# A graph network's edge loop: attribute split one round later, group sums turned first in a round

**Profile.** The page is one execution under the profiler, slowest core; times in us unless marked ns, Lnnn a source line. Parts: engine busy times, 40 slices in busy tenths (PEclk is TensorE's granted clock), DMA queues, the critical chain, the costliest instruction groups (busy, mean ns, idle before and its releaser), DMA issues.

```text
span 933.6 us, 14934 instructions
## 1 busy us (share of the span) xinstructions
PE 829.7 (89%) x5345; PEld 682.4 (73%) x5345; DVE 573.3 (61%) x983; ACT 322.3 (35%) x636; POOL 233.8 (25%) x237
## 2 busy tenths in 40 slices
PE   2999999999999999878787787788788989999995
PEld 1989999888888887766565666566566878878884
DVE  4889998262242445657877787877877431232487
ACT  2422122211131001425656656656656231111210
POOL 1000000000000000347555555555540000045353
PEclk9999999999999999999999999999999989999998
DMA  6101010001002120678767666666660101110243
GB/s 205 38 0 46 1 45 1 1 1 46 1 1 79 35 79 21 212 253 250 211 190 192 183 189 180 193 189 193 184 209 3 46 20 46 46 46 1 79 136 121
DMA packets 56579, 92.68 MB, mean 99 GB/s; under 512 B 6132, under 2 KB 27880, under 8 KB 56526
## 3 DMA queue, kind: packets, MB, share of 16 engines
q0 software_dynamic: 13360, 43.79, 16.2%
q1 hardware_dynamic: 37598, 37.82, 13.0%
q10 hardware_dynamic: 5568, 10.36, 3.2%
HBM read 81.53 MB, written 10.42 MB: 98 GB/s over the span
## 4 chain that ended last, share of the span: by engine, by line
PE 70%; issue 12%; DVE 10%; ACT 4%; DMA 1%; POOL 1%; DVEq 0%; SPq 0%; ACTq 0%; POOLq 0%
PE ps L1176 27%; PE ps L1209 12%; DVE m_lo L966 4%; PE ps L1317 3%; PE ps L1304 3%; PE ps L1318 3%; PE ps L1169 3%; PE ps L1250 3%; PE ps L1249 3%; PE ps L1305 3%; PE ps L1306 3%; PE ps L1390 2%; PE ps L1293 2%; DVE ps L958 2%; ACT eaT_hi L611 1%
## 5 line engine op out<-in xcount | busy, mean ns | idle before, releaser
L453 POOL DMA_INDIRECT gathered<-p_table,srcI x167 | 158.1, 947 | 131.8 <-DVE ps L958 86.1
L1209 PE MATMUL ps<-hot_dst,hot_src 128*128 128x128 f16 x1830 | 116.5, 222 | 4.4 <-DVE hot_src L849 4.4
L1209 PEld LDWEIGHTS ps<-hot_dst,hot_src 128*128 128x128 f16 x1830 | 105.6, 99 | 9.9 <-DVE hot_src L849 8.1
L440 POOL TENSOR_TENSOR xt<-x,h 128x512 f32<-128x512 f32 x10 | 13.2, 1324 | 384.2 <-ACT h L598 384.2
L1304 PE MATMUL ps<-W1b_hi,eaT_hi 128*128 128x512 f32 x167 | 73.1, 438 | 36.8 <-DVE m_lo L966 36.8
L958 DVE TENSOR_TENSOR ps<-ps,gathered 128x1024 f32<-128x1024 f32 x84 | 102.2, 1216 | 1.2 <-PE ps L1306 1.1
L966 DVE SCALAR_TENSOR_TENSOR m_lo<-ps,m_hi 128x1024 fp32r<-128x1024 f32 x84 | 101.3, 1207 | 0.0
L849 DVE TENSOR_SCALAR hot_src<-iota,srcF 128x1280 f16<-128x1280 f16 x183 | 100.1, 547 | 0.0
L1317 PE MATMUL ps<-m_hi,hot 128*128 128x512 f32 x167 | 67.0, 401 | 22.4 <-ACT Rtmp L637 21.5
L618 ACT ACTIVATE m_hi<-ps 128x1024 fp32r<-128x1024 f32 x84 | 84.6, 1007 | 3.9 <-DVE ps L958 3.9
L1250 PE MATMUL ps<-u_lo,AT_r 128*128 128x512 f32 x200 | 77.8, 389 | 0.0
(11 more groups left out here) (224 smaller groups left out, 1651.4 us busy)
## 6 DMA issues: line engine op xcount, KB each, us to landing
ea<-in_edge_attr SPq DMA_DIRECT2D x83, 128.0 KB, 3.7
stage<-in_L_gnn_W_hh SPq DMA_DIRECT2D x3, 1024.0 KB, 5.5
stage<-in_L_gnn_W_ih SPq DMA_DIRECT2D x3, 1024.0 KB, 5.3
gathered<-p_table,srcI POOLq DMA_INDIRECT x167, 3.7
h_stash<-h ACTq DMA_DIRECT2D x10, 256.0 KB, 4.2
p_table<-va ACTq DMA_DIRECT2D x10, 256.0 KB, 3.6
xh_stash<-xt SPq DMA_DIRECT2D x10, 256.0 KB, 8.2
te<-h_stash SPq DMA_DIRECT2D x10, 256.0 KB, 2.9
```

The source lines that it names most:

```text
L453: pool.indirect_dma_start(out=gathered[b][:, j * D:(j + 1) * D], out_offset=None, in_=p_table[:, :], in_offset=bass.IndirectOffsetOnAxis(a ...
L1209: pe.matmul(A[:, s * P:(s + 1) * P], hot_src[j][:, s * P:(s + 1) * P], hot_dst[j][:, :], start=False, stop=False)
```

**Old kernel.**

- time, median of 3: 935.74 us (935.25 to 937.28)
- profiled execution, its span: 936.03 us, 933.6 us
- TensorE busy: 829.7 us (89%)
- VectorE busy: 573.3 us (61%)
- ScalarE busy: 322.3 us (35%)
- GpSimd busy: 233.8 us (25%)
- 420 to 700 us (edge loop), 280 us: TensorE 223.12, VectorE 216.60, ScalarE 175.41, GpSimd 155.42 us busy
- 420 to 440 us: 17 instructions on GpSimd (gathers), DMA share 0.85
- 540 to 560 us: 12 instructions on GpSimd (gathers), DMA share 0.68

**Computes.**

```python
m_in = jnp.concatenate([h[src], edge_attr], axis=1)       # 512 + 128 wide
m = jax.nn.relu(m_in @ W1.T + b1) @ W2.T + b2
agg = jax.ops.segment_sum(m, dst, num_segments=h.shape[0])
...   # gates on agg and h, then x + batch norm
```

**Change tried.** The three engines' lists in the edge loop are put in another order. ScalarE and VectorE split a quad's attributes (`hi_of_edges`, `lo_of_edges`) in the even round after the odd round in which TensorE transposes them; before, they did so in that same odd round. On VectorE the split also comes last in its round. A group's sum is transposed at the start of an odd round of TensorE, where before it was at the end of the even round ahead of it, and VectorE adds it second in that odd round, after `add_gathered` and ahead of `lo_of_messages`. The wait of `transpose_edges` on `R_added` is adapted to that order. No instruction that computes is added or taken out.

```diff
--- before.py
+++ after.py
@@ -669,8 +669,8 @@
                 for n in range(NPAIR):
                     if n >= GP + 2 and (n - 2) % GP == 0:
                         take_window((n - 2) // GP - 1)
-                    if n % 2 and (n + 3) // 2 < NQUAD:
-                        hi_of_edges((n + 3) // 2)
+                    if n % 2 == 0 and 2 <= n // 2 + 1 < NQUAD:
+                        hi_of_edges(n // 2 + 1)
                     distances(n)
                     relu_messages(n)
                     one_hot(n)
@@ -1029,12 +1029,12 @@
                 lo_of_edges(1)
                 for n in range(NPAIR):
                     add_gathered(n, w)
+                    if n >= GP + 3 and (n - 3) % GP == 0:
+                        add_window((n - 3) // GP - 1, w)
                     if n:
                         lo_of_messages(n - 1)
-                    if n % 2 and (n + 3) // 2 < NQUAD:
-                        lo_of_edges((n + 3) // 2)
-                    if n >= GP + 2 and (n - 2) % GP == 0:
-                        add_window((n - 2) // GP - 1, w)
+                    if n % 2 == 0 and 2 <= n // 2 + 1 < NQUAD:
+                        lo_of_edges(n // 2 + 1)
                 lo_of_messages(NPAIR - 1)
                 add_window(NG - 1, w)
                 dve.wait_ge(S["R_all"], w + 1)
@@ -1284,7 +1284,7 @@
                     pe.wait_ge(ea_loaded[n % EB], 16 * (n // EB + 1))
                 if q >= 1:
                     pe.wait_ge(S["ea_lo"], q)
-                turned = (2 * q - 3 - 2) // GP
+                turned = (2 * q - 3 - 3) // GP
                 if turned > 0:
                     pe.wait_ge(S["R_added"], turned)
                 for n in pairs:
@@ -1360,14 +1360,14 @@
                 transpose_edges(1)
                 multiply_edges(0)
                 for n in range(NPAIR):
+                    if n >= GP + 3 and (n - 3) % GP == 0:
+                        turn_window((n - 3) // GP - 1)
                     if n + 1 < NPAIR:
                         multiply_edges(n + 1)
                     if n >= 2:
                         sum_messages(n - 2)
                     if n % 2 and (n + 3) // 2 < NQUAD:
                         transpose_edges((n + 3) // 2)
-                    if n >= GP + 2 and (n - 2) % GP == 0:
-                        turn_window((n - 2) // GP - 1)
                 sum_messages(NPAIR - 2)
                 sum_messages(NPAIR - 1)
                 turn_window(NG - 1)
```

**Predicted.** No engine was full in the edge loop; a ring of waits through three engines set its pace. Three quads fall from 20.97 to 16.4 us, 13 times, saving 59 us: 877 us, range 866 to 894 us.

**Outcome.** Faster: a run takes 7.2% less time than it did.

| | before | after |
|---|---|---|
| time, median | 936.19 us (935.25 to 937.28, 4 runs) | 869.12 us (867.08 to 870.33, 4 runs) |
| ratio | | 0.9281, 95% interval 0.9259 to 0.9303 |
| span of the profiled execution | 933.6 us | 868.5 us |
| first split to last group sum added | 420.24 to 714.58: 294.3 us | 420.92 to 649.90: 229.0 us |
| 440 to 640 us: VectorE, TensorE busy | 155.05, 158.12 of 200 us | 200.00, 200.00 of 200 us |

The kernel is 67.1 us faster by the medians. By the spans it is 65.1 us, and all of that lies in the edge loop (294.3 less 229.0 is 65.3 us). The work is the same: the page of after has as many instructions, and VectorE's busy time is about what it was (573.3 us before).

The account below looks back on a forecast made before the run.

Parts of the forecast that it names:

- The ring: Edge loop, odd round: waits through TensorE, ScalarE and VectorE, with the split among them, set 6.78 us from start to start.
- The inputs: After the change, ScalarE's rounding and VectorE's split, which waited 2.44 and a further 1.56 us, both find their inputs ready.
- The slower side: Even round: ScalarE's rounding ahead of the relu delays the remainder; about 7.4 us per quad, some 962 us; slower 0.03.
- The lists: Edge loop after the change: each engine's own work remains per quad, VectorE about 5.13 us, TensorE 5.17 us.
- The group sum: In every third quad of the edge loop, it adds about 0.6 us to both VectorE and TensorE.
- The allowance: Edge loop, three quads: 16.4 us allowed instead of the summed 16.1 us, for new small waits.
- The gathers: Edge loop: four per quad take 4.7 us, which just suffices; the main risk to the size of the gain.

**Why the prediction was right, and which of its sizes were off.**

The main cause: before, the split of a quad's attributes closed a ring. TensorE's matmuls, the transposes behind them, ScalarE's rounding, VectorE's subtraction, an add and a remainder followed one another, and the remainder let TensorE start again, 6.78 us per quad, with no engine full. Done one round later on both engines, the split opens the ring, and VectorE's own list sets the pace: quads took 5.12 us and the time fell from 936.19 to 869.12 us. With only the split moved the kernel took 881.83 us, 54 of the 67 us.

- **The ring.** The prediction read it from one double round and said that taking the split out leaves each engine its own list. That was right, and it takes both engines. With the group sums in their new place and only ScalarE's rounding moved the kernel took 927.69 us, ordinary quads still 6.78 us; with the group sums there and only VectorE's subtraction moved it took 944.68 us, because the relu stands behind the rounding on ScalarE. The Trainium skill says the same of the queues (PSUM — Partial Sum Buffer, Engine vs sequencer instructions): those of ScalarE, VectorE and GpSimd are strictly first in, first out. These two runs agree with it.
- **The inputs.** The prediction said that both engines that waited then find their inputs ready. VectorE does: between 440 and 640 us its subtraction never waited. ScalarE does not: it still waited for the transposes, 21.1 us in 25 waits (before, 73.5 us in 29). That cost nothing, since the relu behind it was still done in time. The prediction also called VectorE's 1.56 us "a further" wait; it ran mostly beside ScalarE's 2.44 us (from 545.28 to 546.84, ScalarE's to 546.21), and the 6.78 us do not add the two.
- **The slower side.** The prediction named a ring through the relu as the way to a slower kernel, at about 7.4 us per quad and 962 us; the terms it names add up to 7.19 us. The changed kernel does not have it: the relu behind the rounding ends 0.97 us before the remainder that needs it, and between 440 and 640 us no remainder waited. The kernel in which only VectorE's subtraction and the group sums moved has it: 7.07 us per quad, and 9 us slower than before.
- **The lists.** The prediction had VectorE at 5.13 us per quad (measured 5.12) and TensorE, the longer of the two, at 5.17. That step was wrong in order: it is VectorE that sets the pace. With one of TensorE's matmuls halved the time stayed at 868.96 us; with a quarter of VectorE's add left out it fell to 866.33 us, three quads from 15.97 to 15.72 us. TensorE has only that quarter of a microsecond per three quads in hand. In that last kernel TensorE runs without a gap and needs 5.10 us per quad: the forecast counted twice the 2.41 us of a round that starts behind a pause, but the round that follows another directly takes 2.34 us. The sum hardly suffered, because the two lists happen to lie 0.02 us apart; that was luck.
- **The group sum.** It was to add 0.6 us to both lists. VectorE pays 0.60 us (5.72 less 5.12); TensorE pays less: 0.42 us (5.52 less 5.10) in the kernel with the shorter add, where TensorE sets the pace. That is most of the quarter of a microsecond by which VectorE's list is the longer one.
- **The allowance.** The term that was mis-sized most is the 16.4 us for three quads, which held 0.3 us for new small waits above a sum of 16.1 us. They did not come: 15.97 us were measured. The difference of 0.43 us, 13 times, is 5.6 of the 7.9 us by which the time fell below the 877 us forecast; another 1.8 us is that the medians differ by 67.1 us and the loop, all that was summed, by 65.3 us.
- **The gathers.** They were named the main risk, and they kept up. Their landing time rose from 3.7 to 4.1 us and the DMA share from 0.67 to 0.83 (440 to 640 us), but between 440 and 640 us no add waited for one, and GpSimd waited 20.0 us in all for VectorE to free a buffer.

The rest of the gain, about 12.7 us, is the new place of VectorE's add of the group sum. It pays only once the split has moved: then it removes a 0.93 us gap of VectorE in each group. With the split left in the odd round, the same edit took 934.04 us against 935.99 and left three quads at 20.98 us, since there TensorE's next group waits 1.66 us for ScalarE's late copy. The prediction counted this part only as a cost in the new state, which was enough for its sum.

The waits of the changed kernel, and the busy times before (first) and after, show the state in which that leaves the loop:

```profile
POOL gathered L453 <- DVE ps L958: 20.0, 38, 0.7
...
PEld ps L1304 <- DVE eaT_lo L951: 7.1, 27, 0.6
```

```profile
440.00:640.00 200.00, 158.12 (x723) 119.73 (x721) 155.05 (x153) 127.05 (x269) 109.48 (x117) 1.00 0.67 191
...
440.00:640.00 200.00, 200.00 (x954) 157.92 (x952) 200.00 (x202) 172.53 (x353) 140.78 (x149) 1.00 0.83 251
```

The waits give us in total, times and the longest, over 400 to 650 us; the busy times, after the window's bounds and length, the busy us of TensorE, its weight loads, VectorE, ScalarE and GpSimd, then clock, DMA share and GB/s. The Trainium skill (Perfetto Trace Analysis, Identifying the Most-Contended Engine) takes occupancy as a fair measure for VectorE, and for TensorE not the matmuls' busy share but that of the weight loads, among others. For VectorE the runs agree: at 200.00 of 200 us, its list sets the time. For TensorE the weight loads' 79% would suggest a fifth in hand; the run with the shorter add gives 0.25 of 15.97 us, under 2%, and the measurement decides.

**What to carry to other kernels.**

When no engine is full and the same waits return in every period, write down the chain from one start to the next across all engines, and look for a step that has slack in its data but stands early in an in-order list; move it one round later on every engine that handles it, for half of the move can be worse than none. Then add up each engine's own list: that is the new period, and the engine with the longest list is the next target. The longest total wait in a list of waits (here ScalarE's 104 us) is not the cost: moving that engine's step alone, with the group sums already in their new place, brought 6 us of 67 (934.04 to 927.69 us).

**What was not expected of the hardware.**

- The wait that the trace puts before TensorE's weight load is for the most part not time in hand. In the changed kernel the load waited for VectorE's split 27 times, 7.1 us in all, 0.26 us each, while the matmuls showed no gap; 0.5 us per quad taken from VectorE's list brought only 0.08 us per quad (0.25 over three).
- Two full lists and busier DMA engines did not slow VectorE's instructions: with VectorE and TensorE at 200.00 of 200 us and the DMA share up from 0.67 to 0.83, the add of gathered rows took 1,219 ns on average (1,222 before) and the remainder 1,204 ns (1,214 before).
